# Spreading v by six aligned transfers and two TensorE copies per group, with every engine's order of steps written anew

**Trace summary.** One profiled execution on the slowest core, in us unless ns is written; L12 is line 12 of the kernel. 1 busy time (PEld: TensorE's weight loads), 2 busy tenths in 40 slices (PEclk: granted clock), 3 DMA queues, 4 the chain that ended last, 5 costly groups with the idle time before them and its releaser, 6 DMA issues. The chain is left out here.

```text
span 360.9 us, 6233 instructions
## 1 busy us (share of the span) xinstructions
PE 310.1 (86%) x2330; PEld 233.8 (65%) x2330; DVE 255.4 (71%) x527; ACT 170.3 (47%) x349; POOL 111.0 (31%) x117
## 2 busy tenths in 40 slices
...
GB/s 216 222 306 206 122 2 0 31 1 2 2 107 126 3 0 15 15 3 34 126 75 31 2 1 3 8 113 112 2 0 32 0 0 0 1 2 0 29 1 29
DMA packets 9677, 17.84 MB, mean 49 GB/s; under 512 B 2224, under 2 KB 8624, under 8 KB 9136
## 3 DMA queue, kind: packets, MB, share of 16 engines
...
## 5 line engine op out<-in xcount | busy, mean ns | idle before, releaser
L621 PE MATMUL bank<-hT,W 128*128 128x256 f32 x224 | 55.4, 398 | 6.2 <-ACT k_bd L981 4.7
L621 PEld LDWEIGHTS bank<-hT,W 128*128 128x128 f32 x224 | 43.3, 198 | 16.5 <-ACT k_bd L981 5.1
L1508 POOL TENSOR_TENSOR probs<-probs,mask1b 128x512 f32<-128x512 f32 x16 | 21.6, 1369 | 61.9 <-DVE probs L1217 61.9
L1348 DVE TENSOR_TENSOR_SCAN wkv<-dec,wkv 128x512 f32<-128x512 f32 x32 | 38.4, 1223 | 2.2 <-ACT dec L1051 2.2
L621 PE MATMUL bank<-xm,W 128*128 128x256 f32 (+1 forms) x144 | 38.2, 415 | 0.9 <-POOL xm L1525 0.9
L1525 POOL TENSOR_TENSOR xm<-xm,xe 128x512 f32<-128x512 f32 x20 | 24.7, 1255 | 30.4 <-DVE xm L1311 30.4
L621 PEld LDWEIGHTS bank<-xm,W 128*128 128x128 f32 (+1 forms) x144 | 27.4, 199 | 9.6 <-issue 4.2
L621 PE MATMUL bank<-W,hidden 128*128 128x256 f32 x128 | 30.0, 382 | 0.0
L1217 DVE TENSOR_TENSOR probs<-bank,mask 128x512 f32<-128x512 f32 x32 | 20.7, 681 | 12.7 <-PE bank L621 7.4
L1228 DVE TENSOR_TENSOR probs<-probs,row_max 128x512 f32<-128x512 f32 x32 | 27.2, 861 | 0.4
L621 PEld LDWEIGHTS bank<-W,hidden 128*128 128x128 f32 x128 | 23.7, 190 | 5.6 <-issue 2.7
...
## 6 DMA issues: line engine op xcount, KB each, us to landing
wkv<-vT SPq DMA_DIRECT2D x24, 255.5 KB, 7.4
...
```

Of the source, the lines that this page charges most:

```text
L621: return nc.tensor.matmul(o, lhsT, rhs, start=start, stop=stop, **kw)
L1348: v.tensor_tensor_scan(line, lines(dec, n), line, 0.0, ALU.mult, ALU.add).then_inc(s_scanned, 1)
L1508: g.tensor_tensor(pr, pr, mask_of(a, n, mask1b, mask2b), ALU.add).then_inc(s_biased[n % 2], 1)
```

**Starting point.**

| what | before |
|---|---|
| median of 3 runs (lowest to highest) | 359.43 us (358.26 to 362.55) |
| the profiled execution: time, span | 362.73 us, 360.9 us |
| TensorE matmul busy | 310.1 us (86%) |
| TensorE weight load busy (overlaps) | 233.8 us (65%) |
| VectorE busy | 255.4 us (71%) |
| ScalarE busy | 170.3 us (47%) |
| GpSimd busy | 111.0 us (31%) |
| the 24 transfers `wkv<-vT` | 255.5 KB each, median 7.4 us from issue to landing |

**Task.**

```python
def step(s, rkvw):
    r_t, k_t, v_t, w_t = rkvw
    a = k_t[..., :, None] * v_t[..., None, :]
    out = jnp.einsum('bhi,bhij->bhj', r_t, u * a + s)
    s = a + w_t[..., :, None] * s
    return (s, out)
_, out = jax.lax.scan(step, s0, rkvw)
```

**Patch.** In groups 0 to 2 the first pair of lines of `wkv` is filled by TensorE (two `spread` matmuls into PSUM, as in group 3), and six transfers fill the other six lines. Lines stand in the sequence `J_AT` of j, so the transfers of one pair read other rows of `vT` than before. `wkv` starts 15 elements into its tile, so that a transfer writes a whole row of 512 elements that begins at a multiple of 512 elements plus 16, its last element falling on the first column of the next line, where `state_in` writes afterwards. The orders of all five engines are written anew; two stretches of them stand in the diff.

```diff
+SETS_PE = 1
...
+ROW = 16
+J_AT = [0, 2, 4, 6, 1, 3, 5, 7]
...
     "pe": """
...
-    probs_turn.7.1:5 weigh.4.1:76 weigh.5.1 weigh.6.1 norm_turn.3.0:5 weigh.7.1 query.0.2:4 lora_in.0.0:5
-    attended_turn.1.1:6 mix.0.0:7013 attention_out.1.1:6 mix.4.0:7 kvr.0.0:1 decay_in.0.0:6 kvr.1.0:1 kvr.2.0:7
-    decay_out.0.0:6 key.0.2:7 bonus.0.0:6 key.1.2:1 norm_turn.2.1:3 value.0.2:0 mlp_up.0.1:3 mlp_up.1.1:7 mlp_up.2.1:0
-    wkv_sum.0.0:3 mlp_up.3.1:7 scores.0.2:0452 scores_rest.0.2 mlp_down.0.1:7 wkv_sum.1.0 wkv_sum.2.0 wkv_sum.3.0
...
+    norm_turn.0.2:6 weigh.4.1:43 weigh.5.1 weigh.6.1 norm_turn.3.0:0 query.0.2:6 weigh.7.1 lora_in.0.0:0 attended_turn.1.1:3
+    mix.0.0:4217 mix.4.0:3 attention_out.1.1:0 kvr.0.0:1 decay_in.0.0:7 kvr.1.0:1 spread.0.0:73 decay_out.0.0:1 kvr.2.0:7
+    norm_turn.2.1:1 key.0.2:3 value.0.2:6 mlp_up.0.1:7 mlp_up.1.1:1 mlp_up.2.1:3 mlp_down.0.1:7 mlp_up.3.1:1 scores.0.2:3602
+    scores_rest.0.2 mlp_down.1.1 bonus.0.0:1 wkv_sum.0.0:4 wkv_sum.1.0 wkv_sum.2.0 wkv_sum.3.0 gate_in.0.0:3
...
     "act": """
...
-    normed.3.0 lora_out.0.0 attended.1.1 query_out.0.2 kvr_out.0.0 norm.2.1 kvr_out.1.0 decay_tanh.0.0 kvr_out.2.0
-    decay_exp.0.0 state_in.0.0 normed.2.1 state_in.1.0 state_in.2.0 key_out.0.2 value_out.0.2 state_in.3.0 gelu.0.1 gelu.1.1
...
+    probs_exp.5.1 norm.0.2 probs_exp.6.1 probs_exp.7.1 probs_out.4.1 probs_out.5.1 state_in.0.0 probs_out.6.1 probs_out.7.1
+    normed.0.2 normed.3.0 lora_out.0.0 attended.1.1 kvr_out.0.0 decay_tanh.0.0 kvr_out.1.0 norm.2.1 decay_exp.0.0
+    query_out.0.2 state_in.1.0 state_in.2.0 kvr_out.2.0 normed.2.1 key_out.0.2 gelu.0.1 state_in.3.0 value_out.0.2 gelu.1.1
...
 
 
 def by_pe(n):
-    return max(n - BY_DMA, 0)
+    return SET * SETS_PE * min(n, BY_DMA) + S2 * max(n - BY_DMA, 0)
+
+
+def sent(j, n):
+    return n < BY_DMA and j >= SET * SETS_PE
 
 
 def parts_of(groups):
...
         rk = sb("rk", P, TT, HALF, P)
         gate = sb("gate", P, HALF, T)
         s0_sb = sb("s0_sb", P, GROUPS, S2, HALF * GB)
-        wkv = sb("wkv", P, S2, HALF * GB, SEQ)
+        wkv_rows = sb("wkv", P, ROW + S2 * HALF * T)
+        wkv = wkv_rows[:, ROW - 1:ROW - 1 + S2 * HALF * T].rearrange("p (j c t) -> p j c t", j=S2, t=SEQ)
         y_norm = sb("y_norm", P, TT, E)
         nw = sb("nw", P, 4, TT * H2)
         x1 = sb("x1", P, TT, E)
...
 
             def spreads(n):
                 sp.wait_ge(s_kvr_ev, 3 * n + 1)
-                for j in range(S2):
+                for q in range(SETS_PE, SETS):
                     if old(n):
-                        sp.wait_ge(s_wkv_mm, S2 * (old(n) - 1) + j + 1)
-                    row = 32 * (j % RJ) + j // RJ * HH
-                    rows_ = in_line(vT, n)[row:row + HH, 0:HALF * width(n) - 1].unsqueeze(1).broadcast_to([HH, S2, HALF * width(n) - 1])
-                    sp.dma_start(lines(wkv[:, j], n)[:, 1:], rows_).then_inc(s_spread[j // SET], 16)
+                        sp.wait_ge(s_wkv_mm, S2 * (old(n) - 1) + min(SET * (q + 1) + 1, S2))
+                    row = 32 * (J_AT[SET * q] % RJ) + J_AT[SET * q] // RJ * HH
+                    first = ROW + SET * q * HALF * T
+                    for k in range(SET):
+                        at = row + 2 * 32 * k
+                        rows_ = in_line(vT, n)[at:at + HH, :].unsqueeze(1).broadcast_to([HH, S2, HALF * T])
+                        sp.dma_start(wkv_rows[:, first + k * HALF * T:first + (k + 1) * HALF * T], rows_).then_inc(s_spread[q], 16)
 
             def load_weights(i):
                 a = W_AT[W_PIECES[i]][0]
...
                 ps = [claim(f"spread{q}", n, k) for k in range(SET)]
                 for k in range(SET):
                     j = SET * q + k
-                    at = slice(32 * (j % RJ), 32 * (j % RJ) + 32)
-                    sel = C_SEL + j // RJ * P
+                    at = slice(32 * (J_AT[j] % RJ), 32 * (J_AT[j] % RJ) + 32)
+                    sel = C_SEL + J_AT[j] // RJ * P
                     mm(ps[k][:, 0:HALF * width(n)], C[at, sel:sel + P], in_line(vT, n)[at]).then_inc(s_vb_mm, 1)
 
             def wkv_sum(q, n):
...
                 ps = banks[BANKS["wkv", n][0]]
                 for k in range(SET):
                     j = SET * q + k
-                    at = slice(32 * (j % RJ), 32 * (j % RJ) + 32)
-                    sel = C_HEADS + j // RJ * 32
-                    mm(ps[at, 0:HALF * width(n)], C[:, sel:sel + 32], lines(wkv[:, j], n), j < RJ, j >= S2 - RJ,
+                    at = slice(32 * (J_AT[j] % RJ), 32 * (J_AT[j] % RJ) + 32)
+                    sel = C_HEADS + J_AT[j] // RJ * 32
+                    mm(ps[at, 0:HALF * width(n)], C[:, sel:sel + 32], lines(wkv[:, j], n), J_AT[j] < RJ, J_AT[j] >= RJ,
                        skip_group_check=True).then_inc(s_wkv_mm, 1)
 
             def heads_turn(_, n):
...
                     act.wait_ge(s_kv, S2 * old(n))
                     act.wait_ge(s_rk, old(n))
                 if old(n) and i == 0:
-                    for q in range(SETS):
+                    for q in range(SETS_PE, SETS):
                         act.wait_ge(s_spread[q], 16 * SET * by_dma(old(n)))
-                    if by_pe(old(n)):
-                        act.wait_ge(s_vb_mm, S2 * by_pe(old(n)))
+                    act.wait_ge(s_vb_mm, by_pe(old(n)))
                     act.wait_ge(s_bonus_v, old(n))
                 if old(n) and i == 2:
                     act.wait_ge(s_prod, S2 * old(n))
...
             def state_in(q, n):
 
                 act.wait_ge(s_s_loaded, 2 * 16)
-                if n < BY_DMA:
+                if sent(SET * q, n):
                     act.wait_ge(s_spread[q], 16 * SET * (n + 1))
                 elif old(n):
                     act.wait_ge(s_wkv_mm, S2 * (old(n) - 1) + SET * (q + 1))
...
                     dve.wait_ge(s_kvr_ev, 3 * n + 2)
                 k = in_line(kT, n).rearrange("p (c t) -> p c t", t=SEQ)[:, :, 0:SEQ - 1]
                 line = runs(wkv[:, j], n)[:, :, 1:]
-                if n < BY_DMA:
+                if sent(j, n):
                     dve.wait_ge(s_spread[j // SET], 16 * SET * (n + 1))
                     v.tensor_tensor(line, line, k, ALU.mult).then_inc(s_kv, 1)
                 else:
-                    dve.wait_ge(s_vb_mm, S2 * by_pe(n) + j + 1)
+                    dve.wait_ge(s_vb_mm, by_pe(n) + j + 1)
                     if old(n):
                         dve.wait_ge(s_wkv_mm, S2 * (old(n) - 1) + j + 1)
                     vb = bank(f"spread{j // SET}", n, j % SET)[:, 0:HALF * width(n)].rearrange("p (c t) -> p c t", t=SEQ)
...
         C[:, C_PAR + q] = (at // HD % 2 == q) * HD ** -0.5
 
     ctx = a("ctx_2048")
-    s0 = ctx[:, 2:2 + S2].reshape(GROUPS, TT, GB // TT, HALF, P, S2).transpose(4, 0, 5, 1, 3, 2).reshape(P, GROUPS, S2, HALF * GB)
+    s0 = ctx[:, 2:2 + S2].reshape(GROUPS, TT, GB // TT, HALF, P, S2).transpose(4, 0, 5, 1, 3, 2)[:, :, J_AT].reshape(P, GROUPS, S2, HALF * GB)
     state01 = ctx[:, 1::-1].reshape(NB, 2, HALF, P).transpose(3, 1, 2, 0)
     arrays = {
         "x_in_dram": a("x").reshape(NB * SEQ, E),
```

More of the change, by code:

```diff
@@ L82 @@
     "pe": """
[L83 to L87, removed]
@@ L98 @@
[L98 to L102, removed]
@@ L103 @@
[L103 to L112, removed]
@@ L113 @@
-    spread.3.3:64 kvr.2.3:1 bonus.0.3:6 mix.4.3:4 wkv_sum.0.3:1 ffn_gate.0.2:2 wkv_sum.1.3 wkv_sum.2.3 wkv_sum.3.3
-    heads_turn.0.3:6 gate_in.0.3:4 y_turn.0.3:0 ffn_value.0.2:6 wkv_out.0.3:0 norm_turn.4.3:0 ffn_key_last.0.3:06
-    ffn_gate.0.3:0 ffn_value.0.3:6""",
+    warm.0.0:0 warm.1.0:1 warm.2.0:0 warm.3.0:1 norm_turn.0.0:0 warm.4.0:1 key.0.0:2 query.0.0:1 norm_turn.0.1:0
+    scores.0.0:2345 scores_rest.0.0 key.0.1:0 value.0.0:3 query.0.1:4 probs_turn.0.0:3 probs_turn.1.0:5 weigh.0.0:34
@@ new lines @@
+    weigh.1.0 probs_turn.2.0:5 probs_turn.3.0:0 weigh.2.0 weigh.3.0 scores.0.1:0521 scores_rest.0.1 attended_turn.0.0:4
+    key.1.0:3 attention_out.0.0:2 value.1.0:4 value.0.1:2 probs_turn.0.1:1 norm_turn.1.0:3 query.1.0:1 probs_turn.1.1:2
+    scores.1.0:3506 scores_rest.1.0 weigh.0.1:17 probs_turn.2.1:2 probs_turn.3.1:3 weigh.1.1 weigh.2.1 weigh.3.1 key.1.1:6
+    probs_turn.4.0:1 attended_turn.0.1:7 weigh.4.0:14 attention_out.0.1:3 probs_turn.5.0:7 probs_turn.6.0:0 probs_turn.7.0:2
+    weigh.5.0 weigh.6.0 weigh.7.0 attended_turn.1.0:1 norm_turn.1.1:4 attention_out.1.0:2 query.1.1:4 value.1.1:2
@@ new lines @@
+    scores.1.1:4610 norm_turn.2.0:7 scores_rest.1.1 mlp_up.0.0:3 mlp_up.1.0:6 mlp_up.2.0:4 mlp_up.3.0:6 mlp_down.0.0:0
+    mlp_down.1.0 mlp_down.2.0 mlp_down.3.0 probs_turn.4.1:6 probs_turn.5.1:4 probs_turn.6.1:2 probs_turn.7.1:0
+    norm_turn.0.2:6 weigh.4.1:43 weigh.5.1 weigh.6.1 norm_turn.3.0:0 query.0.2:6 weigh.7.1 lora_in.0.0:0 attended_turn.1.1:3
+    mix.0.0:4217 mix.4.0:3 attention_out.1.1:0 kvr.0.0:1 decay_in.0.0:7 kvr.1.0:1 spread.0.0:73 decay_out.0.0:1 kvr.2.0:7
+    norm_turn.2.1:1 key.0.2:3 value.0.2:6 mlp_up.0.1:7 mlp_up.1.1:1 mlp_up.2.1:3 mlp_down.0.1:7 mlp_up.3.1:1 scores.0.2:3602
@@ new lines @@
```

(84 more changed lines are left out.)

72 lines of the change are left out of this document (20 added, 52 removed).

**Predicted.** The prediction took TensorE to bound the kernel over most of its span. It summed 359.4 - 7 (hole) - 1 (shorter waits) + 2.6 (added matmuls) to about 354 us, range 347 to 361 us.

**Outcome.** Faster: a run takes 3.5% less time than it did.

The changed kernel takes 346.74 us (median of 4 runs, 346.14 to 348.71) against 358.85 us of the kernel before (4 runs, 358.02 to 362.55): a ratio of 0.965, with a 95% interval of 0.957 to 0.973.

A forecast was written before the change was run, and what follows sets the result against it.

The forecast's parts named there:

- the hole in TensorE's work from 110 to 150 us: Stretch where TensorE is busy 33.30 of 40 us, beginning with group 0's transfers; 7 of 9.7 us counted as gain.
- The step that failed: Groups 1 and 2: about 1 us off for shorter waits, 2.6 us on for added matmuls.
- the 1 us for shorter waits: Groups 1 and 2: shorter waits worth about 1 us, by estimate.
- the added matmuls: Six more on TensorE, 1.28 us each, 7.7 us; group 0's fall into the hole, half of 5.1 us counted, 2.6 us.
- Alignment: Transfers in groups 0 to 2: remaining rows on aligned addresses should shorten the 7.4 us to landing; no separate term.
- The new order of all steps: Step order of the engines: the forecast sum has no term for it by itself.
- The tail: Stretch after group 3: keeps its work, no term in the sum.
- The slow side: Transfers land no sooner, TensorE's 4.7 us wait returns, 7.7 us of matmuls added: about 367 us; slower by over 2%: 0.08.

**Why the prediction was wrong in size, and where it was right.**

**The main cause.** Before, VectorE and ScalarE were idle for 30.3 us, added up, because the spread lines of v had not come from the transfers; after, for 2.4 us. TensorE, which in places waited behind them, was idle for 50.8 us before and 39.2 us after. Two parts of the change bring the lines sooner, and their gains overlap. TensorE fills the first pair of lines, so that VectorE and the first state step on ScalarE start without a transfer and two transfers fewer are sent: with this part alone, in the new order of steps, 6.4 us of the wait is left, and the kernel took 350.7 us where the kernel before took 362.3 us. And the transfers read their rows in another sequence, which brought six issues from 10.56 to 8.17 us: with this part alone (eight transfers, no copies), 16.1 us of the wait is left, and the kernel took 353.8 us where the kernel before took 360.6 us. With neither, in the new order, it took 364.0 us beside that same 360.6 us. So the copies are the larger part.

**The direction and the mechanism** were right: the hole in TensorE's work from 110 to 150 us came from VectorE, and from TensorE behind ScalarE, waiting for the transfers of group 0. It closed, from 33.30 to 38.58 us of work in those 40 us, and the granted clock of TensorE rose there from 0.91 of full speed to 1.00 (that is from a mix of its two levels, 1.2 and 2.4 GHz, to the upper one throughout). The prediction counted 7 us for it. With the new transfers in the old order of steps, where the two traces can be laid over each other, the stretch of group 0 (from its copy of v to the next group's) shrank by 6.1 us, 4.5 us of it TensorE's idle time.

**The step that failed** is the one for groups 1 and 2. It took 1 us off for shorter waits there and put 2.6 us on for TensorE's added matmuls, 1.6 us longer in sum. With only the transfers and copies changed, those two groups' stretches shrank by 2.3 and 4.8 us, 7.1 us shorter in sum. TensorE's idle time in them fell by 3.1 and 3.2 us, and its work took 0.7 us less in spite of the added matmuls, at a granted clock that rose from 0.97 to 1.00 and from 0.88 to 0.92. The 8.7 us between forecast and trace cover the 7.3 us by which the sum missed; they are somewhat too large, since the traced execution before took 362.73 us and its median was 358.85 us. Two readings led to the miss.

First, the 1 us for shorter waits was an estimate from no row. VectorE waited 2.4 us for transfers in these groups, all in group 1; ScalarE's waits were longer: 4.3 us in group 1 and 6.8 us in one piece in group 2. ScalarE works its list in order, so the state step that waited for a transfer held up attention's steps and the copy of k behind it; TensorE then waited 2.5 us for such a step of attention in group 1 and 3.0 us in group 2. Both waits are gone with the new transfers. The prediction had named just this mechanism for group 0 and not looked for it in the groups behind.

Second, the added matmuls were priced at 1.28 us each, two records of 640 ns one after the other, 7.7 us for six. In the trace after, the four records of a pair lie inside 1.13 us, so the three pairs cost 3.4 us. The row that the prediction read showed it already: the 16 records of group 3 start between 307.6 and 311.3 us, which leaves under 0.6 us for each of the eight matmuls. The two matmuls of a pair read different blocks of 32 partitions, and run at the same time; with a pair that read the same 32 partitions, the four records took 1.98 us. The Trainium skill, page "TensorE: Matmul & The Clock Gate", section "The mechanism" (of packing small matmuls), states that matmuls on different row groups of the array overlap; both numbers agree.

**Alignment** was named as what would shorten the time to landing. That time did fall, from 7.4 to 5.9 us, but for another reason, so the forecast of it was right by luck. With aligned whole rows in the old sequence it stayed at 7.3 us, and alignment changed nothing in the issues: with the rows one element behind the start of the tile, the six issues took 8.18 us, and with rows of 511 elements 8.14 us, against 8.17 us. What did it is which partitions neighbouring transfers read: 10.56 us with pairs 32 partitions apart (such as 64 and 96), 8.17 us with pairs 64 apart, 8.09 us with pairs 16 apart. The issues of eight transfers of the same eight blocks of rows took 14.84 us in the old sequence and 11.20 us in the new one (with address and length of the rows changed too). The Trainium skill, page "SBUF — State Buffer", section "Door 1: The DMA port swizzle", gives a rule that fits all three: 16 partitions reach four of the sixteen ports, and a partition 32 further on has the same port, one 16 or 64 further on another. The Trainium skill, page "SBUF — State Buffer", section "Can I just issue two DMAs to hit both halves?", reports that two concurrent transfers, one from partition 0 and one from partition 64, gained only 6% over a single one, by which little would be expected of alternating halves; here six issues with pairs 64 apart took 23% less than with pairs 32 apart ((10.56 - 8.17) / 10.56), and the measurement decides.

**The new order of all steps** was not counted as a gain by itself, rightly: with the old transfers the kernel was slower by 0.8% (ratio 1.004 to 1.013). On top of the new transfers and copies it brought 349.8 us to 348.2 us, which the runs can't tell from nothing.

**The tail** was expected to keep its work: from the last copy of v to the end of VectorE's last step it took 53.2 us before and 53.4 us with the new transfers in the old order.

**The slow side**, that transfers land no sooner and the added matmuls lengthen TensorE's work to about 367 us, didn't come: the landing time fell, and TensorE's busy time fell by 5.0 us between the two traces in spite of the added matmuls. Of that, 3.2 us lie in its largest group, whose mean matmul took 384 ns instead of 398; the mean granted clock was 0.959 in the trace after and 0.933 in the one before.

What stays open: the ports themselves are not seen in the trace; that they are what neighbours share is inferred from three sequences that fit the rule. What the address or the length of a row would do on their own without TensorE's copies was not tried, nor were the copies apart from the two transfers that they save, nor either part of the change alone in the old order. How much of the clock's rise belongs to the change is not shown either: the kernel before, run again, showed clocks from 0.929 to 0.956.
